# Weight loads, start-up work and instruction orders of a fused attention, state-space and attention kernel

### What is the reference?

```python
# layer 0: cross-attention, 16 heads of 64, keys and values from a 77-token context
q = query @ Wq + bq; k = key @ Wk + bk; v = value @ Wv + bv
scores = where(mask, -inf, q @ k.T / sqrt(64)); out = softmax(scores) @ v @ Wo + bo
x = layernorm(query + out) * gamma + beta
# layer 1a: state-space block on x (in_proj, causal convolution of 4 taps, scan, gate, out_proj)
zxbcdt = rms(x, norm_w) @ in_proj_w
xBC = silu(conv(xBC)); dt = softplus(zxbcdt[..., -8:] + dt_bias)
h = h * exp(dt * A) + (dt * xh) * B; y = h @ C + D_skip * xh
x = x + rms(y * silu(z), gnorm_w) @ out_proj_w
# layer 1b: cross-attention, 8 heads of 32, on the same context
x = x + softmax((ln(x) @ Wq) @ (ctx @ Wk).T / sqrt(32)) @ (ctx @ Wv) @ Wo
```

### What does the change do?

- Wk is loaded in six parts (four of one block of 128 columns each, then two of two) with a wait for each part; before, in four parts of two blocks. WqT comes in four loads rather than two.
- The first mask is loaded right behind the first part of Wk. The `rows` tile moves from ahead of Wv to behind Wo. The layer-1 weights come in two halves: keys and values ahead of Wo, the other half last.
- Five matmuls run at the start in place of ten; ScalarE runs one small copy at its start.
- The first tile's scores wait for the part of `qk` that each group of heads reads, not for all of it.
- The preparation of the second mask and of the decay rates moves behind the first scores; some moves go to the other place in their engine's order.
- `middle` and the seven `last_steps` lists of TensorE, VectorE, ScalarE and GpSimd are written in new orders, with some waits added.

```diff
+K_LOADS = [(0, 1), (1, 2), (2, 3), (3, 4), (4, 6), (6, J0)]
+Q_LOADS = 4
...
-WARM_UP = 10
+WARM_UP = 5
...
-        wk, wv = sb("wk", [P, len(K_SPLIT), KD, H0 * DH0 // len(K_SPLIT)]), sb("wv", [P, KD, H0 * DH0])
+        wk, wv = sb("wk", [P, J0, KD, P]), sb("wv", [P, KD, H0 * DH0])
...
+                if t:
+                    load_mask(t)
+
+            def load_mask(t):
...
             sp.dma_start(ctxT[:, :, :], a["ctxT"]).then_inc(ld_ctx, 16)
-            for part in range(len(K_SPLIT)):
-                sp.dma_start(wk[:, part], a["Wk"][part]).then_inc(ld_wk[part], 16)
-            for part in range(2):
-                js = slice(part * J0 // 2, (part + 1) * J0 // 2)
+            sp.dma_start(wk[:, 0:1], a["Wk"][:, 0:1]).then_inc(ld_wk[0], 16)
+            load_mask(0)
+            for part, (j0, j1) in enumerate(K_LOADS[1:], 1):
+                sp.dma_start(wk[:, j0:j1], a["Wk"][:, j0:j1]).then_inc(ld_wk[part], 16)
+            for part in range(Q_LOADS):
+                js = slice(part * J0 // Q_LOADS, (part + 1) * J0 // Q_LOADS)
                 sp.dma_start(wqT[:, js, :], a["WqT"][:, js, :]).then_inc(ld_wq[part], 16)
             load(0)
-            sp.dma_start(rv[:, :], a["rows"].partition_broadcast(P)).then_inc(ld_small, 16)
             sp.dma_start(wv[:, :, :], a["Wv"]).then_inc(ld_wv, 16)
+            sp.dma_start(wl1[:, 0:2], a["l1"][:, 0:2]).then_inc(ld_l1_kv, 16)
             sp.dma_start(wo[:, :, :], a["Wo"]).then_inc(ld_wo, 16)
-            sp.dma_start(wl1[:, :, :, :], a["l1"]).then_inc(ld_l1, 16)
+            sp.dma_start(rv[:, :], a["rows"].partition_broadcast(P)).then_inc(ld_rows, 16)
             sp.dma_start(w_in[:, :, :], a["in_proj"]).then_inc(ld_win, 16)
             sp.dma_start(w_out[:, :, :], a["out_proj"]).then_inc(ld_wout, 16)
+            sp.dma_start(wl1[:, 2:4], a["l1"][:, 2:4]).then_inc(ld_l1_qo, 16)
...
-            pool.wait_ge(ld_small, 32)
+            pool.wait_ge(ld_rows, 16)
...
-            middle = [(h_scale, 2), (state_tail, 4), (halo, 2), (residual, 1), (x_weight, 3), (y0_scale, 1)]
+            middle = [(h_scale, 2), (halo, 2), (state_tail, 4), (residual, 1), (x_weight, 3), (y0_scale, 1)]
...
+            act.wait_ge(zeroed, 1)
+            act.copy(junk[:, 0:1], hn[:, 0:1])
+            half = QK_FILL + 2
...
-            act.wait_ge(ld_small, 32)
-            act.activation(a_neg, a_neg, ACT.Exp).then_inc(aneg_exp, 1)
...
+            act.wait_ge(ld_rows, 16)
+            act.activation(a_neg, a_neg, ACT.Exp).then_inc(aneg_exp, 1)
...
-                    moves(range(QK_FILL, VT_FILL))
-
-
-            dve.wait_ge(ld_small, 32)
-            dve.tensor_scalar(keep1[:, :], mask1_u8, -1.0, 1.0, ALU.mult, ALU.add)
-            for r, part in enumerate(bf16_parts(MASKED1, 3)):
-                dve.tensor_scalar(mrow1[32 * r:32 * r + 1, :, :],
-                                  mask1_u8[32 * r:32 * r + 1, :].unsqueeze(1).to_broadcast([1, H1, SK]),
-                                  part, None, ALU.mult)
-            dve.wait_ge(aneg_exp, 1)
-            dve.tensor_scalar(a_neg, a_neg, -1.0, -1e30, ALU.mult, ALU.max).then_inc(prep, 1)
+                moves((range(QK_FILL, QK_FILL + 3), range(QK_FILL + 3, VT_FILL))[part])
...
+            dve.wait_ge(ld_mask1, 16)
+            dve.tensor_scalar(keep1[:, :], mask1_u8, -1.0, 1.0, ALU.mult, ALU.add)
+            for r, part in enumerate(bf16_parts(MASKED1, 3)):
+                e = dve.tensor_scalar(mrow1[32 * r:32 * r + 1, :, :],
+                                  mask1_u8[32 * r:32 * r + 1, :].unsqueeze(1).to_broadcast([1, H1, SK]),
+                                  part, None, ALU.mult)
+            e.then_inc(prep, 1)
...
+            dve.wait_ge(ld_rows, 16)
+            dve.wait_ge(aneg_exp, 1)
+            dve.tensor_scalar(a_neg, a_neg, -1.0, -1e30, ALU.mult, ALU.max).then_inc(prep, 1)
...
+                        for part, load in enumerate(loads):
+                            if load[0] == j:
+                                pe.wait_ge(ld_wk[part], 16)
...
+                    if g == 2 and t > 2:
+                        pe.wait_ge(dt_step, 2 * t - 5)
...
+                    if t == 0:
+                        for n in {QK_FILL + (h1 - 1) // 2 - 1, QK_FILL + (h1 - 1) // 2}:
+                            moved(n)
...
-            for part, split in enumerate(K_SPLIT):
-                pe.wait_ge(ld_wk[part], 16)
-                project(KT_FILL + part, lambda k, j: wk[:, j // 2, k, j % 2 * P:(j % 2 + 1) * P], [split])
+            project(KT_FILL, lambda k, j: wk[:, j, k, :], K_SPLIT, K_LOADS)
...
-                if j % (J0 // 2) == 0:
-                    pe.wait_ge(ld_wq[j // (J0 // 2)], 16)
+                if j % (J0 // Q_LOADS) == 0:
+                    pe.wait_ge(ld_wq[j // (J0 // Q_LOADS)], 16)
...
-            for n in (VT_FILL - 2, VT_FILL - 1):
-                moved(n)
...
-            pe.wait_ge(prep, 4)
 
             pe.wait_ge(ld_wv, 16)
             project(VT_FILL, lambda k, j: wv[:, k, j * P:(j + 1) * P], J_SPLIT)
-            pe.wait_ge(ld_l1, 16)
-            project(KT1_FILL, lambda k, j: wl1[:, 2, k, j * P:(j + 1) * P], [(0, KD)])
+            pe.wait_ge(ld_l1_kv, 16)
+            project(KT1_FILL, lambda k, j: wl1[:, 1, k, j * P:(j + 1) * P], [(0, KD)])
...
-            middle = [(late_fill_second, 0), (late_fill_first, 0), (scores0, 0), (turn_hn, 2), (add_state, 4),
-                      (turn_probs0, 1), (project_bc, 2), (project_dt, 2), (project_in, 2), (attend0, 1), (decays, 3),
-                      (turn_x, 3), (turn_b, 3)]
+            pe.wait_ge(prep, 5)
+            middle = [(late_fill_first, 0), (late_fill_second, 0), (scores0, 0), (turn_hn, 2), (add_state, 4),
+                      (turn_probs0, 1), (project_bc, 2), (project_dt, 2), (project_in, 2), (attend0, 1), (turn_b, 3),
+                      (decays, 3), (turn_x, 3)]
             run_steps(MIDDLE, middle, whole_only, carried_only)
             last_steps = [
-                [(late_fill_first, 0),],
-                [(scores0, 1), (turn_hn, 3), (add_state, 5), (turn_probs0, 2), (project_dt, 3), (project_bc, 3),
-                 (project_in, 3), (decays, 4), (attend0, 2), (turn_x, 4), (turn_b, 4), (scores0, 0),
-                 (turn_probs0, 1), (turn_hn, 2), (add_state, 4), (project_bc, 2), (project_dt, 2), (project_in, 2),
-                 (attend0, 1), (turn_x, 3), (decays, 3), (inherit, 3), (turn_b, 3), (decays_between, 3),
-                 (turn_probs0, 0), (mix, 3), (turn_hn, 1), (add_state, 3), (project_bc, 1), (project_dt, 1),
-                 (turn_u, 3), (project_in, 1), (turn_x, 2)],
-                [(decays, 3), (attend0, 1), (project_out, 4), (decays_between, 3), (inherit, 3)],
-                [(turn_b, 4),],
-                [(mix, 5), (turn_hn, 3), (turn_xn, 6), (add_state, 5), (project_bc, 3), (project_dt, 3), (turn_u, 5),
-                 (project_in, 3), (turn_x, 4), (scores1, 6), (decays, 4), (project_out, 5), (decays_between, 4),
-                 (turn_b, 4), (inherit, 4), (add_state, 4), (mix, 4), (turn_probs1, 6), (inherit, 3), (turn_x, 3)],
-                [(decays, 4), (decays_between, 4), (turn_xn, 6), (turn_u, 5), (mix, 4), (project_out, 5),
-                 (scores1, 6), (turn_u, 4), (attend1, 7), (turn_xn, 5), (project_out, 4), (turn_probs1, 6),
-                 (scores1, 5), (turn_xn, 4), (attend1, 6), (scores1, 4), (turn_probs1, 5), (attend1, 5),
-                 (turn_probs1, 4)],
-                [(attend1, 5),]]
+                [(late_fill_first, 0), (scores0, 0), (turn_hn, 2), (add_state, 4), (turn_probs0, 1), (project_bc, 2),
+                 (project_dt, 2)],
+                [(project_in, 3), (turn_b, 4), (attend0, 2), (decays, 4), (turn_x, 4), (scores0, 0), (add_state, 4),
+                 (turn_hn, 2), (turn_probs0, 1), (project_dt, 2), (project_bc, 2), (project_in, 2), (turn_x, 3),
+                 (attend0, 1), (turn_b, 3), (decays, 3), (inherit, 3), (decays_between, 3), (turn_probs0, 0),
+                 (mix, 3), (turn_hn, 1), (add_state, 3), (project_bc, 1), (project_dt, 1), (turn_u, 3),
+                 (project_in, 1)],
+                [(turn_x, 3), (attend0, 1), (project_out, 4)],
+                [(decays, 4), (decays_between, 4), (turn_b, 4), (inherit, 4), (mix, 4), (turn_hn, 2), (add_state, 4),
+                 (project_bc, 2), (project_dt, 2), (turn_u, 4)],
+                [(turn_xn, 6), (project_in, 3), (turn_x, 4), (scores1, 6), (decays, 4), (decays_between, 4),
+                 (project_out, 5), (turn_b, 4), (inherit, 4), (mix, 4), (add_state, 4), (turn_probs1, 6),
+                 (inherit, 3), (turn_x, 3), (turn_xn, 5), (decays, 3), (decays_between, 3), (turn_u, 4), (mix, 3),
+                 (project_out, 4), (scores1, 5), (turn_u, 3), (attend1, 6), (turn_xn, 4), (project_out, 3),
+                 (turn_probs1, 5), (scores1, 4)],
+                [(turn_xn, 4), (attend1, 6), (scores1, 4), (turn_probs1, 5), (attend1, 5)],
```

(83 more changed lines are left out.)

8 lines of the change are left out of this document (removed).

### What did one profiled run look like?

The page is one execution under the profiler, slowest core; times in us unless marked ns, Lnnn a source line. Parts: engine busy times, 40 slices in busy tenths (PEclk is TensorE's granted clock), DMA queues, the critical chain, the costliest instruction groups (busy, mean ns, idle before and its releaser), DMA issues.

```text
span 223.6 us, 3751 instructions; the slowest of 8 cores (221.9 to 223.6 us)
## 1 busy us (share of the span) xinstructions
PE 212.9 (95%) x1143; PEld 164.6 (74%) x1143; DVE 176.6 (79%) x430; ACT 120.8 (54%) x343; POOL 70.7 (32%) x137
## 2 busy tenths in 40 slices
PE   7998999999999999999999999989999997999984
PEld 6885887676968859859768768867777774688763
DVE  6268785676999989978998889977957999757770
ACT  0067204425839497577588479476635954455421
POOL 8500031012112041131241171178089264931100
DMA  2899950101102002002010000000000000000001
GB/s 65 232 224 310 348 239 3 31 18 25 25 3 49 1 0 52 1 7 46 0 33 15 10 18 0 0 23 3 1 0 3 1 0 0 3 0 23 0 26 47
DMA packets 5762, 10.55 MB, mean 47 GB/s; under 512 B 1520, under 2 KB 4208, under 8 KB 5232
## 3 DMA queue, kind: packets, MB, share of 16 engines
q1 hardware_dynamic: 5456, 10.27, 16.2%
q10 hardware_dynamic: 288, 0.04, 0.1%
HBM read 9.79 MB, written 0.52 MB: 46 GB/s over the span
## 4 chain that ended last, share of the span: by engine, by line
PE 66%; DMA 9%; DVE 9%; POOL 4%; issue 4%; ACT 3%; SPq 3%; DVEq 0%; POOLq 0%; ACTq 0%
PE ps L1227 18%; PE ps L1210 13%; DMA wl<-in_l 9%; PE ps L1248 7%; PE ps L1175 4%; PE ps L1220 4%; DVE xbc L982 3%; PE ps L1373 3%; PE ps L1310 2%; PE ps L1359 2%; PE ps L1214 2%; PE ps L1401 2%; PE ps L1269 2%; PE ps L1393 1%; PE ps L1319 1%
## 5 line engine op out<-in xcount | busy, mean ns | idle before, releaser
L1227 PE MATMUL ps<-vo,pT 128*128 128x256 f32 (+1 forms) x200 | 46.9, 381 | 1.6 <-ACT pT L594 1.6
L1227 PEld LDWEIGHTS ps<-vo,pT 128*128 128x128 f32 (+1 forms) x200 | 36.5, 190 | 6.9 <-issue 2.8
L1210 PE MATMUL ps<-qk,xT 128*128 128x462 f32 (+1 forms) x96 | 37.1, 508 | 0.6 <-DVE qk L1027 0.6
L982 DVE SCALAR_TENSOR_TENSOR xbc<-raw,cols,xbc 128x128 f32<-128x128 f32 x132 | 36.9, 347 | 0.4
L1210 PEld LDWEIGHTS ps<-qk,xT 128*128 128x128 f32 x96 | 18.0, 190 | 13.5 <-issue 10.8
L1248 PE MATMUL ps<-hnT,w_in 128*128 128x128 f32 x180 | 23.4, 280 | 0.0
L1248 PEld LDWEIGHTS ps<-hnT,w_in 128*128 128x128 f32 x180 | 21.3, 192 | 2.3 <-issue 2.0
L824 DVE TENSOR_REDUCE mx<-ps 128x6 f32<-128x462 f32 (+1 forms) x32 | 17.7, 553 | 3.7 <-PE ps L1214 3.2
L594 ACT COPY pT<-ps 128x512 f32<-128x512 f32 (+1 forms) x28 | 12.9, 492 | 14.1 <-PE ps L1220 14.1
L703 ACT ACTIVATE xbc<-raw,cols 128x128 f32<-128x128 f32 x44 | 18.7, 484 | 0.5
L588 ACT ACTIVATE sc<-sc 128x462 f32<-128x462 f32 (+1 forms) x24 | 12.5, 546 | 7.6 <-DVE sc L830 7.5
(11 more groups left out here) (174 smaller groups left out, 439.6 us busy)
## 6 DMA issues: line engine op xcount, KB each, us to landing
w_in<-in_in_proj SPq DMA_DIRECT2D x1, 1288.0 KB, 22.9
wk<-in_Wk SPq DMA_DIRECT2D x4, 256.0 KB, 7.1
wqT<-in_WqT SPq DMA_DIRECT2D x2, 512.0 KB, 10.5
xT<-in_xT SPq DMA_DIRECT2D x8, 128.0 KB, 2.0
wv<-in_Wv SPq DMA_DIRECT2D x1, 1024.0 KB, 15.6
wo<-in_Wo SPq DMA_DIRECT2D x1, 1024.0 KB, 18.7
wl<-in_l SPq DMA_DIRECT2D x1, 1024.0 KB, 20.4
xb<-in_x SPq DMA_DIRECT2D x8, 128.0 KB, 2.6
```

Source lines behind the costliest of these rows:

```text
L982: dve.scalar_tensor_tensor(x, raw[:, j, k - 1:k - 1 + P], cw[:, j, k - 1:k], x, ALU.mult, ALU.add).then_inc(done, 1)
L1210: pe.matmul(ps[g][:, 0:w], xT[:, k, :], qk0[:, k, h0 * SK:h0 * SK + w], start=(k == 0), stop=False)
L1227: m = pe.matmul(acc, pT[0:rows, k, :], vo[0:rows, k * D:(k + 1) * D], start=(k == 0), stop=(k == len(kts) - 1))
```

### What were the times without the change?

| what | before |
|---|---|
| profiled execution | 225.4 us, span 223.6 us on the slowest core |
| the eight spans | 221.9 to 223.6 us |
| TensorE busy | 212.9 us of the span (95%) |
| VectorE / ScalarE / GpSimd busy | 176.6 / 120.8 / 70.7 us |
| granted TensorE clock | 1.00 on all cores |
| TensorE busy in 28.4 to 43 us | 14.58 of 14.60 us |
| TensorE busy in 43 to 140 us | 96.67 of 97.00 us |
| TensorE busy in 140 to 170, 170 to 200, 200 to 224 us | 28.60 of 30, 28.30 of 30, 19.58 of 24 us |

### What happened to the run time?

New time over old: 1.0344, so slower.

| | before | after |
|---|---|---|
| median | 225.32 us (225.28 to 225.44, 4 executions) | 232.93 us (232.41 to 233.42, 4 executions) |
| ratio | 1 | 1.0344, interval 1.0323 to 1.0364 |
| spans of the eight cores, profiled execution | 221.9 to 223.6 us | 224.1 to 231.0 us |

A forecast was written before the change was run, and what follows sets the result against it. TensorE was taken to bound the kernel, busy 212.9 us of a 223.6 us span. From 225.34 us, 2.6 us for the prologue and 0.4 us after 140 us were subtracted, giving about 222.3 us, between 220.4 and 224.4 us.

The forecast's parts named there:

- a gain of 0.4 us: After 140 us: the new lists may win or lose a microsecond or two, counted as 0.4 us of gain.
- the 7.5 us of TensorE's idle time after 140 us: After 140 us: TensorE idles 7.5 us in waits running through VectorE, ScalarE and GpSimd; its last steps nearly keep their order.
- 2.6 us earlier: Prologue: four places to win (products with Wk, bias row, `qk`, layer-1 weights) give about 2.6 us together.
- 2.5 us of waste: Start of the prologue: five start-up matmuls in place of ten free TensorE about 2.5 us earlier, but it then waits for Wk.
- complete at 9.7 us: Prologue: Wk's last load, issued near 2.6 us and taking a median 7.1 us, completes Wk at about 9.7 us.
- 10.4 us as forecast: Prologue: products with Wk end at about 10.4 us instead of 11.6 us, thanks to finer parts, a gain of 1.2 us.
- the bias row: Prologue: the 0.35 us wait for the bias row goes in part, with the early table load.
- the first tile's folded keys: Prologue: the first scores' 0.63 us wait for `qk` goes, as each group waits for its own heads.
- the layer-1 weights: Prologue: the 0.69 us wait for these weights goes, as their first half lands ahead of Wo.
- The lists of the middle: From 28.4 to 140 us: TensorE has next to no idle time, so a new order can win almost nothing.
- carried on one for one: Middle of the kernel: whatever the prologue ends earlier should be carried through in full.
- The other side that was named: After 140 us: new orders and waits make VectorE 4 us late, about 226.5 us; chance of slower 0.08.

### Why was the prediction wrong?

The prediction was 222.3 us (220.4 to 224.4); the measured time is 232.93 us against 225.32 us before.

**The main cause: the new lists cost 4.4 us, where a gain of 0.4 us was forecast.** The lists are the written orders in which each engine goes through its work on the tiles. The step that failed is the one that took the 7.5 us of TensorE's idle time after 140 us as something the new orders could win from, give or take two microseconds. With the new lists alone on the old prologue, the kernel took 229.52 us against 225.17 us (ratio 1.0190, 1.0166 to 1.0215). The loss has two parts, both in the tail, which is the stretch from the last tile's scores (near 128 us) to the end. On the cores that kept their clock it grew from 94.5 to 94.8 us with the old lists to 95.9 to 96.0 us, 1.3 us: in part new short waits for ScalarE, among them 0.57 us in front of the output product for `xnT`. The three waits that were added with the lists cost nothing by themselves: in the three kernels that had them with the old lists, the tail was 94.5 to 94.7 us. What they cost under the new orders was not measured apart. The other part is TensorE's clock. In the three kernels with the new lists, 11 of 24 profiled cores had one or two stretches of 3.4 us at half clock between 128 and 216 us, which cost 1.6 to 1.7 us each; in the five profiled kernels with the old lists, none of 40 cores had one. The clocks of all executions, traced or not, agree: with the new lists alone 11 of 32 cores had a mean clock of 0.992 or less, against 1 of 112 with the kernel before on the same chip. The loss is not foreign to the old lists, only rarer: on a second chip the kernel before had it on 14 of 200 cores, in 11 of 25 executions, and where in the kernel is not known there. The kernel ends with its slowest core, and in each of the three profiled kernels with the new lists one core had two such stretches. On the slowest core of the changed kernel this stretch took 99.23 us against 94.67 us, 4.6 of its 7.4 us.

**The second cause: the prologue ends 2.8 us later on the slowest core, where 2.6 us earlier was forecast.** The end of the prologue is taken at the second tile's scores, 40.42 us against 37.65 us. The step that failed is that idle time of TensorE, while it waits for the weights Wk, would cost only itself. With five start-up matmuls in place of ten, the slowest core stood idle for 2.74 us near 8 us and then ran at half clock for 10.2 us, which costs 5.1 us. Five matmuls alone in the kernel before gave 229.43 us, ratio 1.0111 (1.0063 to 1.0159), with seven of eight cores at the second tile's scores 1.3 to 3.1 us later than the latest core of before. The granted clock was 0.50 from 10 to 15 us, right behind the wait, and 1.00 from 20 us on, with TensorE busy from 9.2 us. The Trainium skill, in "TensorE: Matmul & The Clock Gate", section "Part 1: The HAM clock gate", says that the throttled state is the default and activity lifts it. The trace agrees with that. The last five start-up matmuls had looked like 2.5 us of waste (dropping them freed TensorE 1.9 us earlier, at 5.4 us), and were what kept the clock up until Wk came.

**Wk was taken to be complete at 9.7 us; it came later.** The forecast kept the landing of before for a load cut in six with another load put between. Its last part was issued at 4.0 us, not 2.6 us, and loads took up to 7.8 us. On the slowest core TensorE had the third part only at 9.23 us, 0.5 us later than it had begun the same 24 products before, and these ended at 14.95 us, not at 10.4 us as forecast (before: 11.6 us); 2.8 us of that is the half clock. With ten start-up matmuls and the old lists one core waited for a later part until 11.30 us. That kernel with six loads took 228.42 us (ratio 1.0049, 1.0000 to 1.0099), and with four loads and the mask behind them 225.01 us (ratio 0.9991, 0.9964 to 1.0018). The two ran on different chips, so 1.3 us by the ratios is safer than 3.4 us by the medians, and as the intervals overlap its size is not sure.

**The causes do not simply add up.** Lists (4.4 us), five matmuls (2.5 to 3 us) and six loads (about 1.3 us) are each a maximum over eight cores, and the last two act through the same clock: five matmuls alone stand at a ratio of 1.0111, but five matmuls with the new loads and the old lists only at 1.0070 (1.0023 to 1.0117). Put back alone into the changed kernel, ten matmuls gave 231.91 us (ratio 1.0158, 1.0049 to 1.0268) and the old lists 228.79 us (ratio 1.0070), where the whole change has 1.0344. By the medians that gives back 1.0 and 4.1 us, by the ratios about 4 and 6 us. The kernel before took 226.48 us on the chip of these two runs, so the ratios are the safer measure. By both the lists are the larger part.

**What held.** The waits of the prologue for the bias row (0.35 us), for the first tile's folded keys (0.63 us) and for the layer-1 weights (0.69 us) are gone. The lists of the middle changed nothing: 91.35 us against 91.28 us between the second and the last tile's scores. On the cores whose clock held in the prologue, the first scores began 1.7 to 2.6 us earlier; but the forecast that this is carried on one for one failed too: at the second scores such cores were 0.5 us ahead or even 0.5 us behind. ScalarE waits for the second tile's mask, whose transfer is queued behind the weights and lands near 33.7 us, before it moves `vz`, and TensorE then waits 1.3 to 2.0 us for it. This is read from the trace; moving the mask out of ScalarE's way was not tried.

**The other side that was named** (new orders and waits make VectorE late by 4 us after 140 us, 226.5 us) named the place and, to 0.4 us, the cost of the lists, but not the way: only 1.3 us of it is lateness, and that of ScalarE and not of VectorE. On a core at full clock TensorE's waits for VectorE in the tail were 2.3 us before and 2.2 us after, those for ScalarE 1.3 and 2.6 us.

**Open.** Why the clock falls on some cores and not on others with the same waits is not settled. Nor is which engine's list makes the 1.3 us. Taking only the new wait for `xnT` away was not tried, since by the code ScalarE's read for `xnT` and the output product use two halves of one PSUM bank, and in the new order could then do so at once. The Trainium skill, in "PSUM — Partial Sum Buffer", section "PSUM bank collisions raise a hardware error", says that two engines that touch the same bank and the same 32 partitions at the same time raise an error. No run here shows it.

### What carries over to other kernels?

Idle time of TensorE is not free even where a transfer sets the pace: before start-up matmuls are removed, look at what the engine does until the next load lands, and at the granted clock of every core. In a kernel on eight cores a loss that hits one core in three (11 of 32 here) is paid in every execution, since the slowest core sets the time (four of four here). Read the cores one by one, and measure from one landmark to the next (here from the last tile's scores to the end), where cores at full clock agree within 0.3 us. A new order that adds short waits in a stretch where TensorE already waits may cost more in clock than in waiting.

### What did the runs show of the hardware?

- The clock was lost behind waits that were short and scattered: on the slowest core of the changed kernel none from 148 to 154 us was over about 1.04 us, and yet 3.4 us at half clock followed. With nearly the same waits other cores kept theirs (core 0 with the new lists alone: in the tail the same seven groups of waits as the core of the changed kernel that kept its clock, none over 1.0 us, clock 1.000).
- The low stretches of the tail were about 3.4 us long on all 11 cores that had one or two; in the prologue they were about 3.4, 6.8 or 10.2 us long.
- A recorded mean clock of 1.000 is no proof: with five start-up matmuls in the kernel before, cores 0 and 6 had 1.000, but their 32 products with Wk took 7.08 us, where other cores took 3.69 us in the kernel before. Durations of the same products have to be compared as well.
- A wait of 2.09 us for Wk behind ten start-up matmuls did not bring the clock down, and one of 0.99 us behind five did (core 3 of the changed kernel, 6.8 us at half clock).
